# Set-up loads in another order on three queues, and GpSimd issuing the keys' transfers

**Profiler page.** How to read it: one execution, slowest core, us unless ns; L and a number is a source line. 1 busy time by engine, 2 the same in 40 slices (tenths; PEclk the granted TensorE clock), 3 DMA queues, 4 the chain that set the end, 5 groups by cost and what they waited for, 6 DMA issues and landing times.

```text
span 1838.8 us, 31043 instructions
## 1 busy us (share of the span) xinstructions
PE 1633.3 (89%) x12304; PEld 989.4 (54%) x12304; DVE 1212.2 (66%) x2544; ACT 936.8 (51%) x1378; POOL 130.3 (7%) x103
## 2 busy tenths in 40 slices
PE   0045899989999999989999999999999899999998
PEld 0033236764576536754576536764567536764566
DVE  0564667685776767685876767676876767775743
ACT  0031266536654466545655366545655366545655
POOL 2000011001100011000110011000110011000100
PEclk9986699999999999999999999999999999999999
DMA  1222100111002000111002010111002010010000
GB/s 50 87 74 50 25 13 1 34 28 44 1 1 61 23 22 1 32 31 44 1 1 61 10 35 1 28 35 44 1 1 61 1 45 1 23 39 10 1 10 10
DMA packets 31209, 48.08 MB, mean 26 GB/s; under 512 B 7380, under 2 KB 26004, under 8 KB 29687
## 3 DMA queue, kind: packets, MB, share of 16 engines
q1 hardware_dynamic: 28760, 39.81, 8.2%
q10 hardware_dynamic: 2304, 6.29, 0.9%
HBM read 20.71 MB, written 6.29 MB: 15 GB/s over the span
## 4 chain that ended last, share of the span: by engine, by line
PE 66%; DVE 21%; ACT 4%; issue 3%; DMA 3%; SPq 3%; POOL 1%; DVEq 0%; ACTq 0%; POOLq 0%
PE ps L429 19%; PE ps L703 15%; PE ps L650 12%; PE ps L463 7%; DVE mx L1127 6%; PE ps L584 3%; DVE acc L1283 3%; DVE room L1299 3%; DMA tmp<-w_conv 3%; PE ps L506 2%; PE ps L493 2%; DVE norm_stats L968 1%; PE ps L436 1%; PE ps L466 1%; ACT room L864 1%
## 5 line engine op out<-in xcount | busy, mean ns | idle before, releaser
L864 ACT ACTIVATE room<-ps,b_sb 128x512 f32<-128x512 f32 x384 | 263.2, 685 | 464.5 <-PE ps L429 463.2
L703 PE MATMUL ps<-wout_h,room 128*128 128x192 f16 x3072 | 462.8, 247 | 5.4 <-DVE acc L1283 5.4
L1299 DVE SCALAR_TENSOR_TENSOR room<-room 128x512 f16<-128x512 f32 x384 | 263.5, 689 | 178.1 <-ACT room L870 173.1
L703 PE MATMUL ps<-wout_l,room 128*128 128x192 f16 x1536 | 379.7, 247 | 0.0
L842 ACT ACTIVATE room<-ps 128x1024 f32<-128x1024 f32 (+3 forms) x288 | 229.7, 811 | 174.6 <-PE ps L466 119.4
L703 PEld LDWEIGHTS ps<-wout_h,room 128*128 128x128 f16 x3072 | 288.1, 98 | 44.3 <-DVE acc L1283 11.8
L1127 DVE TENSOR_REDUCE mx<-ps 128x2 f32<-128x1024 f32 (+3 forms) x288 | 265.7, 951 | 58.9 <-PE ps L588 30.5
L870 ACT ACTIVATE room<-room 128x512 f16<-128x512 f32 x384 | 241.9, 630 | 34.6 <-ACT room L864 1.1
L650 PE MATMUL ps<-room,v 128*64 128x512 f32 (+3 forms) x1152 | 246.7, 511 | 0.0
L584 PE MATMUL ps<-qk 96*128 96x512 f16 (+3 forms) x576 | 161.3, 352 | 52.0 <-DVE mx L1127 28.8
L703 PEld LDWEIGHTS ps<-wout_l,room 128*128 128x128 f16 x1536 | 151.1, 98 | 27.8 <-issue 0.8
(11 more groups left out here) (207 smaller groups left out, 2273.2 us busy)
## 6 DMA issues: line engine op xcount, KB each, us to landing
qk<-qk_all SPq DMA_DIRECT2D x192, 64.0 KB, 2.1
xc<-x_ch SPq DMA_DIRECT2D x8, 768.0 KB, 5.8
xt<-x_tok SPq DMA_DIRECT2D x8, 768.0 KB, 7.1
qk<-qk_all SPq DMA_DIRECT2D x192, 32.0 KB, 1.9
out<-acc ACTq DMA_DIRECT2D x16, 384.0 KB, 2.6
room<-w_in SPq DMA_DIRECT2D x2, 1024.0 KB, 15.9
room<-w_out SPq DMA_DIRECT2D x2, 1024.0 KB, 5.0
room<-w_in SPq DMA_DIRECT2D x2, 802.0 KB, 16.4
```

The lines of the kernel that those rows point to most:

```text
L703: mm = pe.matmul(dst, hid[:, s, tok], w[:, n, :], start=(k == 0 and m == 0 and t % 2 == 0), stop=False, skip_group_check=True)
L864: act.activation(h32[:, i % N_H, :], ps[:, H_BANK[i], :], ACT.Gelu, scale=1 / (U_SCALE * W_SCALE), bias=b1_sb[:, n:n + 1])\
L1299: V.scalar_tensor_tensor(out=h_l[:, s, :], in0=h32[:, s, :], scalar=A_SCALE, in1=h_h[:, s, :], op0=ALU.mult, op1=ALU.subtract)\
```

**Timings so far.**

| what | before |
| --- | --- |
| time, median of 3 runs | 1838.46 us (1836.42 to 1839.32) |
| the profiled execution's own time | 1840.61 us |
| its span | 1838.8 us |
| PE busy | 1633.3 us (89%) |
| VectorE (DVE) busy | 1212.2 us (66%) |
| ScalarE (ACT) busy | 936.8 us (51%) |
| GpSimd (POOL) busy | 130.3 us (7%) |
| chain that ended last | PE 66%, DVE 21%, ACT 4%, issue 3%, DMA 3%, SyncE's queue 3% |
| DMA tmp<-w_conv in that chain | 3% |
| PE busy in the first two slices of 46 us | 0 tenths |

**Task.**

```python
def reference(x, ...):                       # x: 8 x 192 x 32 x 32
    x = x + _L0_conv_ref(_gn(x), ...)        # group norm; 1x1 convolutions q, k, v, p with batch norm;
                                             # values rounded to 0..4; linear attention k^T v, 8 heads
    t = _to_tokens(x)                        # 8 x 1024 x 192
    t = t + _L1_attn_ref(_ln_t(t), ...)      # causal softmax attention, 6 heads of 32
    t = t + _L1_ffn_ref(_ln_t(t), ...)       # 4 experts 192 -> 768 -> 192, exact gelu, top 2 gated
    return _from_tokens(t, x)

# batch norm after a convolution:
s = gamma / jnp.sqrt(var + BN_EPS)
y * s[None, :, None, None] + (beta - mean * s)[None, :, None, None]
```

**Modification.** The loads at the start are spread over the queues of SyncE (constants, channels, convolution weights, then the pieces) and ScalarE (batch norm rows, tokens, then the late small ones). The convolution weights come as 96 rows, the 97th being filled by GpSimd; the batch norm rows come as one transfer of 96 rows and one of a single row. VectorE's set-up is cut into parts, with the first steps of image 0's front between them; the biases `b2` are prepared at the end of the front. The staging of the pieces is woven in later. GpSimd issues the keys' transfers, 12 for each half of the tokens; SyncE keeps those of the queries.

```diff
-PIECE_AT = tuple(3 * (n + 1) for n in range(7))
+PIECE_AT = (10, 12, 14, 16, 18, 20, 21.5)
-FRONT_AT = {... "clip": 5.5, ...}
+FRONT_AT = {... "clip": 6, ...}
...
 # SyncE
-            for dst, src in ((kst[:, :], consts), (bn_st[:, :, :], bn_rows), (bq_st[:, :, :], bn_q),
-                             (b1_sb[:, :], b1), (b2_st[:, :], b2), (gb_sb[:, :, :], gate_b),
-                             (tmp[0:CC + 1, 0:2 * NCV], w_conv)):
-                sp.dma_start(dst, src).then_inc(small_in, 16)
-            load(0, False)
+            sp.dma_start(kst[:, :], consts).then_inc(small_in, 16)
+            sp.dma_start(xc[:, :, :], x_ch[0]).then_inc(x_ch_in, 16)
+            sp.dma_start(wc[0:CC, :, :], w_conv).then_inc(small_in, 16)
...
 # SyncE, spread(img): the queries stay
                                 sp.dma_start(q4[dst, r:HEADS:4, tok], qk[row, q, 0:3:2, tok])\
                                   .then_inc(heads_in[b], 16)
-                                sp.dma_start(k4[dst, r, tok], qk[row, k, 1, tok]).then_inc(heads_in[b], 16)
...
 # PE, front: the maxima
                     if i == 0:
                         pe.wait_ge(heads_in[0], at(heads_in[0], img, whole(heads_in[0])))
+                        pe.wait_ge(keys_in[0], at(keys_in[0], img, whole(keys_in[0])))
                     if i == NM // 3:
                         pe.wait_ge(heads_in[1], at(heads_in[1], img, whole(heads_in[1])))
+                        pe.wait_ge(keys_in[1], at(keys_in[1], img, whole(keys_in[1])))
...
 # PE, start
-            pe.wait_ge(consts_ready, 1)
             first = Aside(front(0, False))
+            first.until(FRONT_AT["sums2"])
+            pe.wait_ge(consts_ready, 1)
             first.until(FRONT_AT["turn"])
             pe.wait_ge(stage_lo, len(pieces))
             first.finish()
+            pe.wait_ge(b2_ready, 1)
...
 # ScalarE, start
+            for b in range(2):
+                rows = slice(b * CC, CC + b)
+                act.dma_start(bn_st[rows, :, :], bn_rows[rows]).then_inc(rows_in, 16)
+            act.dma_start(bq_st[:, :, :], bn_q).then_inc(rows_in, 16)
+            act.dma_start(xt[:, :, :], x_tok[0]).then_inc(x_tok_in, 16)
+            for dst, src in ((b1_sb[:, :], b1), (b2_st[:, :], b2), (gb_sb[:, :, :], gate_b)):
+                act.dma_start(dst, src).then_inc(late_in, 16)
             act.wait_ge(setup_dve, 2)
...
-                first.until(PIECE_AT[n])
+                if n:
+                    first.until(PIECE_AT[n])
...
 # GpSimd
+            def spread_keys(img):
+                for b in range(NB):
+                    tok = slice(b * QB, (b + 1) * QB)
+                    pool.wait_ge(qk_hi, at(qk_hi, img, QK_PARTS * (b + 1)))
+                    pool.wait_ge(qk_lo, at(qk_lo, img, QK_PARTS * (b + 1)))
+                    for r in range(4):
+                        row = slice(D * r, D * r + D)
+                        for n, (q, k) in enumerate(ROWS):
+                            dst = slice(D * n, D * n + D)
+                            if r < 2:
+                                pool.dma_start(k4[dst, r, tok], qk[row, k, 1, tok]).then_inc(keys_in[b], 16)
+                            else:
+                                pool.dma_start(k4[dst, r:HEADS:2, tok], qk[row, k, 1:3, tok])\
+                                    .then_inc(keys_in[b], 16)
...
 # GpSimd, attend(img), behind the power for the first layer norm
+                spread_keys(img)
...
 # VectorE, start
-            dve.wait_ge(small_in, 16 * n_small)
+            first = Aside(front(0, False))
+            dve.wait_ge(rows_in, 16 * n_rows)
+            step(V.tensor_scalar(bn_t[:, 0, :], bn_st[:, 3, :], 1e-5, None, ALU.add))
+            step(V.tensor_scalar(bq_t[:, 0, :], bq_st[:, :, 3], 1e-5, None, ALU.add))
+            dve.wait_ge(small_in, 16 * n_small)
+            first.until(FRONT_AT["stats"])
...
+            first.until(FRONT_AT["sums"])
+            dve.wait_ge(setup_act, 2)
+            step(V.reciprocal(bn_t[:, 1, :], bn_t[:, 1, :]))
+            first.until(FRONT_AT["variance"])
+            newton(bn_t[:, 1, :], bn_t[:, 0, :], bn_t[:, 2, :], bn_t[:, 1, :])
+            first.until(FRONT_AT["clip"])
...
             V.memset(gate[:, :, :], 0.0).then_inc(consts_ready, 1)
-            first = Aside(front(0, False))
+            first.until(FRONT_AT["xs"] + 1)
             for n, (kind, c0, w) in enumerate(pieces):
                 dve.wait_ge(stage_hi, n + 1)
...
                 first.until(PIECE_AT[n])
+            first.until(FRONT_AT["maxima"] - 0.5)
+            dve.wait_ge(late_in, 16 * n_late)
+            # the four operations on b2, moved here
             first.finish()
...
 # host
-    conv = np.concatenate([halves(conv), np.zeros((1, 2, 4 * C), np.float32)])
+    conv = halves(conv)
```

More of the change, by code:

```diff
@@ L67 @@
 N_P32, N_H = 5, 4
-N_FILLS = 11
+N_FILLS = 12
 TAIL_AT = ({"wo": 20, "residual": 20, "norm": 24, "turn": 27, "high": 28, "low": 28, "scores": 31,
@@ L79 @@
             "gate": 10, "best": 13})
-FRONT_AT = {"stats": 3, "sums": 4.5, "sums2": 5.5, "variance": 5.5, "clip": 5.5, "xs": 8.5,
+FRONT_AT = {"stats": 3, "sums": 4.5, "sums2": 5.5, "variance": 5.5, "clip": 6, "xs": 8.5,
             "q": 10.5, "q_int": 11.5, "kv": 12.5, "kv_int": 13, "kvm": 16.5, "kvm_split": 17.5,
@@ L266, in build @@
         bq_t = sb("bq_t", [CC, 4, 2], F32)
-        b2_st = room32[0:2, 9 * C:13 * C]
-        b2_t = room32[0:2, 13 * C:15 * C].bitcast(F16)
+        wc = u[0:CC + 1, :, :].rearrange("p t c -> p (t c)")[:, 0:2 * NCV].rearrange("p (c n) -> p c n", c=2)
+        acc_flat = acc[:, :, :].rearrange("p t c -> p (t c)")
+        b2_st = acc_flat[0:2, 0:4 * C]
+        b2_t = acc_flat[0:2, 4 * C:6 * C].bitcast(F16)
         ps = ctx.enter_context(nc.psum_tensor("ps", [P, 8, QB], F32))
         small_in = sem("small_in")
+        rows_in = sem("rows_in")
+        late_in = sem("late_in")
         stage_in = [sem("stage_in0"), sem("stage_in1")]
@@ L280, in build @@
         consts_ready = sem("consts_ready")
+        b2_ready = sem("b2_ready")
         x_ch_in = sem("x_ch_in", 16)
@@ L311, in build @@
         qk_lo = sem("qk_lo", QK_PARTS * NB)
-        heads_in = [sem("heads_in0", 16 * 2 * 3 * 4), sem("heads_in1", 16 * 2 * 3 * 4)]
+        heads_in = [sem("heads_in0", 16 * 3 * 4), sem("heads_in1", 16 * 3 * 4)]
+        keys_in = [sem("keys_in0", 16 * 3 * 4), sem("keys_in1", 16 * 3 * 4)]
         v_ps = sem("v_ps", NT // 2)
@@ L356, in build @@
         pieces += [("out", c0, min(W, FLAT - c0)) for c0 in range(0, FLAT, W)]
-        n_small = 7
+        n_small, n_rows, n_late = 2, 3, 3
         wout_h_flat = wout_h[:, :, :].rearrange("p k c -> p (k c)")
@@ L365, in _, with load @@
         def _(sp):
-            def load(img, later):
-                if later:
-                    sp.wait_ge(xs_ready, at(xs_ready, img, 0))
+            def load(img):
+                sp.wait_ge(xs_ready, at(xs_ready, img, 0))
                 sp.dma_start(xc[:, :, :], x_ch[img]).then_inc(x_ch_in, 16)
-                if later:
-                    sp.wait_ge(t1_ready, at(t1_ready, img, 0))
+                sp.wait_ge(t1_ready, at(t1_ready, img, 0))
                 sp.dma_start(xt[:, :, :], x_tok[img]).then_inc(x_tok_in, 16)
@@ L388, in spread @@
                                   .then_inc(heads_in[b], 16)
-                                sp.dma_start(k4[dst, r, tok], qk[row, k, 1, tok]).then_inc(heads_in[b], 16)
                             else:
                                 sp.dma_start(q4[dst, r, tok], qk[row, q, 0, tok]).then_inc(heads_in[b], 16)
-                                sp.dma_start(k4[dst, r:HEADS:2, tok], qk[row, k, 1:3, tok])\
-                                  .then_inc(heads_in[b], 16)
                 for b in range(NB):
@@ L414, in _ @@
                 spread(img)
-                load(img + 1, True)
+                load(img + 1)
             spread(B - 1)
@@ L887, in _ @@
                 act.activation(dst, src, ACT.Copy, scale=W_SCALE).then_inc(stage_hi, 1)
-                first.until(PIECE_AT[n])
-            act.wait_ge(consts_ready, 1)
+                if n:
+                    first.until(PIECE_AT[n])
+            act.wait_ge(late_in, 16 * n_late)
             first.finish()
@@ L905, in _ @@
                      (o_l[TAIL:TAIL + 1, 1, :], 0.0), (b2_sb[:, :], 0.0),
-                     (b2_ones[:, :], 0.0), (b2_ones[0:2, :], A_SCALE))
+                     (b2_ones[:, :], 0.0), (wc[CC:CC + 1, :, :], 0.0), (b2_ones[0:2, :], A_SCALE))
             assert len(fills) == N_FILLS
@@ L1304, in experts @@
                 following.finish()
-            dve.wait_ge(small_in, 16 * n_small)
[L1308 to L1327, removed]
-            dve.wait_ge(setup_pool, N_FILLS)
-            V.tensor_tensor(b2_sb[0:2, :], b2_st[:, :], b2_t[:, :], ALU.subtract).then_inc(setup_dve, 1)
@@ L1330, in _ @@
[L1330 to L1339, removed]
@@ L1342, in _ @@
[L1342 to L1348, removed]
@@ L1349, in _ @@
```

(57 more changed lines are left out.)

**After the run.** New time over old: 0.9603, so faster.

| what | before | after |
| --- | --- | --- |
| time, median | 1838.8 us (4 runs) | 1766.47 us (4 runs, 1765.05 to 1769.36) |
| ratio after to before | | 0.9603 (95% interval 0.9591 to 0.9615) |
| span of the profiled execution | 1838.8 us | 1764.7 us |
| PE busy | 1633.3 us (89%) | 1631.4 us (92%) |
| VectorE busy | 1212.2 us | 1212.8 us |

The kernel is faster by 4%, some 73 us. No compute engine but GpSimd has another amount of work; it now issues 192 transfers. PE and VectorE do the same in a shorter span.

The account below looks back on a forecast made before the run. The prediction took image 0's late start, waiting for loads, and from there PE (69.46 of 75 us in a later image) to bound the kernel. Sum: 1838 - 55 (start) - 8 (keys) + 5 (disturbance) = 1780 us, range 1762 to 1800.

Parts of the forecast that it names:

- the larger term: Start of image 0, ahead of PE's work: earlier loads and set-up, less staging moved behind, save net 55 us.
- the term of the keys: Image 0's key transfers: half issued by GpSimd at 1 us each, second block arrives at 177, about 8 us saved.
- the allowance for later images: Later images, PE nearly full: no gain; GpSimd and VectorE disturb each other by 1 us an image, 5 in the sum.
- Loads of 18 us, then 23 us to the convolution: Start of image 0: 3.3 MB at 179 GB/s, set-up 23 instead of 37 us; convolution at 41 instead of 101.86, 61 saved.
- The stretch from convolution to transposes growing from 37 to 43 us: Image 0, convolution to first norm's transposes: seven weight pieces staged behind the convolution stretch 37 us to about 43.
- The slower case: Keys' issues on GpSimd at 2.5 us: image 0 loses 28 us, later images 98, total about 1909 us; slower 0.04.

**Why the prediction was right, and where it was off.**

The time was forecast at 1780 us (1762 to 1800); it is 1766.5. The direction, the place and the larger term were right; the term of the keys was undersized, one of its readings of the trace was wrong, and the allowance for later images was not needed.

**The main cause.** Two loads of 97 rows, the batch norm rows (873 KB) and the convolution weights (582 KB), moved at 26 to 28 GB/s with 0.06 to 0.07 of the DMA engines' time, one engine's share of sixteen, and everything waited until 65 us. Splitting each into 96 rows and one, and nothing else, took the old kernel from 1840.7 to 1786.62 us: 52 (by the ratio) to 54 (by the medians) of the 73 us. Putting the 97 rows back into the new kernel cost 53 (1819.08 us). The Trainium skill, page "DMA: Bandwidth & Descriptors", section "Why a DMA increments its semaphore by 16 and not by 1", states the rule: a transfer is spread over the largest number of engines, at most 16, that divides the outermost dimension of its source and of its destination; 97 is prime, so one engine, and on the queues of SyncE and ScalarE the lowest-numbered ones are taken. The traces agree: 28 GB/s with 97 rows against 258 with 96, and two such loads on two queues ran at 26 to 27 GB/s together. Which of the sixteen engines it is, no row shows.

**Loads of 18 us, then 23 us to the convolution: right.** The forecast took 3.3 MB at 179 GB/s and let the convolution start at 41 us. The weights landed at 15.7, with data at 258 GB/s, and 23.6 us later, at 39.33, it started. That the 97-row loads were the fault, and not the queue's order, was taken for granted there: the forecast only estimates that loads of 96 rows run like the staging. The old kernel with nothing but its 97 rows split, 1786.62 us, is what shows it.

**The stretch from convolution to transposes growing from 37 to 43 us, as the staging moves behind it: right.** It measured 42.2 (39.33 to 81.50). So the new order of loads, set-up and staging is worth little by itself. With only the rows split, the transposes started at 85.89; with the new order too, at 81.50, which is 4.4 us. Up to the convolution the new order saves 9.3 us (48.64 to 39.33): its set-up takes 23.6 us instead of 37.4 behind the weights, which land 4.5 us later (15.7 instead of 11.2). The stretch behind, with the staging in it, takes 4.9 of them back (37.3 us grow to 42.2). No run takes the parts of the set-up apart (statistics between its steps, biases and staging moved behind).

**The keys, 8 us: right mechanism, too small.** The forecast let GpSimd issue half of the 48 transfers, so that the second block of heads arrives sooner and the first twelve maxima decide when the second third of the maxima starts. The step that was mis-sized is GpSimd's issue, estimated at 1 us. It measured 0.50 us for a transfer of 32 KB and 0.54 for one of 64 KB. Rows of the kernel after for the two lines, from the view of one source line (count: shortest, median, longest ns):

```profile
L940 POOL DMA_DIRECT2D qk<-qk_all x96: 498/498/679, 91.3 to 1535.8; - x96
```

```profile
L942 POOL DMA_DIRECT2D qk<-qk_all x96: 536/536/598, 94.4 to 1538.9; - x96
```

So GpSimd issues its 24 in about 12.5 us and SyncE its 24 in 16.6, side by side, where 48 in a row had taken 32.7. The second block landed before the first twelve maxima were through, and they alone set the start of the second third, as forecast. It came 14.0 us sooner after the first issue than before (20.96 instead of 35.0 us). With the keys put back on SyncE the kernel took 1781.2 us, 14.5 more.

The forecast also misread which wait was which: it put the 11.4 us in front of the second third. In the trace of before PE idles 11.42 us in front of the first maximum and 6.26 in front of the second third. So the saving has two parts, and the forecast speaks of the second only: the first block of heads comes 8.2 us sooner after the first issue (8.8 instead of 17.0 us), and the second third no longer waits behind it (12.1 us from the first matmul of the maxima instead of 18.0). The 8 us that the forecast named for the second block alone are more than that wait could give; that they are near the measured 8.2 of the first block is chance.

**5 us for GpSimd and VectorE disturbing each other in later images: not there.** In a later image of the new kernel, with GpSimd's issues between VectorE's maxima, a maximum took 950 ns in the mean, as before. Later images were forecast to gain nothing, since PE fills them, and gained nothing: 74.1 us were gained at the first Gelu of image 0, and 74.1 at the end.

**The slower case, an issue of 2.5 us on GpSimd,** is out by the measured 0.50 to 0.54 us.

**Sum.** Forecast 55 + 8 - 5 = 58 us. In the two traces: 57.8 up to the transposes, 2.3 from the transposes to the first transfer of the heads, which no step of the forecast had, and 14.0 from the keys, together 74.1; by the medians 72.3. Sorted by cause, in the traces: 53.4 for the 96 rows (transposes at 85.89 instead of 139.28 in the old kernel with the rows split), 4.4 for the new order of loads, set-up and staging (85.89 to 81.50), 2.3 for projections at a higher granted clock (4.50 us instead of 6.80), and 14.0 for the keys. The 2.3 are luck as far as the runs show: the projections took 6.46 to 6.93 us in all five other kernels that were profiled, also in the one that differs only in the keys. Of the three queues in the change, the second one for the first loads is worth nothing (1766.18 us with all of them on SyncE). The third matters for the issues of the keys. The Trainium skill, page "DMA: Bandwidth & Descriptors", section "Rules for kernel authors", says that spreading transfers over issuing engines saves issue time only, not bandwidth. Both runs agree: 1766.18 us with the first loads on one queue against 1766.47 on two, and 1781.2 with the keys' issues back on SyncE.

**What to carry to other kernels.**

Look at the DMA share of a stretch that only waits for loads: about 0.06 with a large transfer in flight means one engine of sixteen, and then the outermost size of the transfer is the first thing to change; 96 rows and one row are better than 97. Before reordering loads or adding a queue, make every one of them spread, as order and queues were worth little once that was so: 4.4 us and nothing, against 53. Where many small transfers lie in front of a consumer, count issues times their time on one queue: 48 of 0.64 us were 31 us on the path, and half of them on an idle GpSimd took 14 us off it. And where a row of waits gives a total and a longest one, look in the timeline for which instruction waited the longest before building on it.

**What the runs showed of the hardware that was not expected.**

The loads behind a one-engine transfer also held their issuing queue. In the kernel before, SyncE's issue of the channels took 17.01 us instead of the 0.39 of the same line in later images; in the new kernel with 97 rows ScalarE's issue of the small query rows took 15.46 us instead of 0.32. The timelines of the kernel before and of the new kernel with 97 rows:

```profile
20.00 17.01 SPq L369 DMA_DIRECT2D xc<-x_ch  x1
```

```profile
1.32 15.46 ACTq L883 DMA_DIRECT2D bq_st<-bn_q  x1
```

TensorE's clock rose at different moments for the same instructions. In the kernel before, in the new one and in the new one with all first loads on one queue, TensorE had waited 7.8 us in front of the transposes that precede the projections. The first 20 projections of image 0 took 4.50 us in the kernel after, at a granted clock of 1.00 (the level of 2.4 GHz), and 6.59 us with all loads on one queue, where the stretch was granted 0.68 on average, between the levels of 1.2 and 2.4 GHz. Stretches of the transposes and of the projections, first of the kernel after, then of the one with all first loads on one queue:

```profile
81.50:85.80 4.30, 3.35 (x16) 3.11 (x16) 2.51 (x6) 1.94 (x2) 0.00 (x0) 0.66 0.00 0
85.80:91.00 5.20, 5.13 (x24) 2.37 (x25) 3.31 (x5) 2.50 (x5) 0.00 (x0) 1.00 0.00 0
```

```profile
78.80:83.10 4.30, 3.65 (x16) 3.25 (x16) 2.51 (x6) 1.64 (x2) 0.00 (x0) 0.50 0.00 0
83.10:89.80 6.70, 6.62 (x21) 2.58 (x22) 3.09 (x5) 2.21 (x5) 0.00 (x0) 0.68 0.00 0
```

The clock had already risen during the transposes in the one (0.66) and was still at the lower level, 1.2 GHz, in the other (0.50). This swallowed 2.1 of the 2.7 us by which the transposes had started earlier. The new kernel is the exception among the six that were profiled. The same 20 projections in the chains of waits of the kernel before, of the old kernel with the rows split, of the new one with 97 rows and of the new one with the keys on SyncE:

```profile
143.66 6.80 PE ps L429 x20
```

```profile
90.26 6.71 PE ps L431 x20
```

```profile
137.22 6.46 PE ps L428 x20
```

```profile
85.59 6.93 PE ps L431 x20
```

The last of these differs from the new kernel only in work behind the projections, and its transposes start within 0.3 us of the same time (81.21 against 81.50), so the change itself does not explain the higher clock. Each of these is one profiled execution, so whether a given kernel always meets its clock at the same moment stays open.
